# Cross-attention and expert layer on one core: the first pair's rows are loaded and normalised alone, and the other pairs' rows wait behind the output-weight folds

### What does this kernel compute?

```python
n = _layernorm(x)                                  # x: (16, 56, 128)
q = einsum('...i,hio->...ho', n, Wq); k = einsum('...i,hio->...ho', ctx, Wk)
v = einsum('...i,hio->...ho', ctx, Wv)             # ctx: (16, 1500, 128)
probs = softmax(where(mask, einsum('...ihj,...khj->...hik', q, k) / sqrt(56), -inf))
out = einsum('...hij,...jhk->...ihk', probs, v)    # heads of 64
x = x + out.reshape(..., 16 * 64) @ Wo
x = x + ffn(_layernorm(x))                         # self-attention and experts
```

### Which lines change?

The rows of pair 0 are loaded by transfers of their own, and normalised alone; the other seven pairs' rows are loaded behind the second half of the query and key weights, their statistics are taken right after pair 0 is turned, and the rest of their normalisation is spread over VectorE's score chunks 9, 12 and 15. Their transposes stand behind the last output-weight fold (chunk 18), and the copies out of PSUM stand there on ScalarE. The identity is loaded earlier. ScalarE and VectorE round the first query groups in front of the first keys. Keys of sequence 1 are split at chunks 17 and 20. Four of the matmuls on zeros are left out, and GpSimd waits for one normalised pair only.

```diff
--- before.py
+++ after.py
@@ -34,7 +34,7 @@
 MIDDLE, MH = M // MT, M % MT
 LOW = 32
 
-WARM = 18
+WARM = 14
 NA, LAG_E = 5, 4
 RMS_EPS = 1e-6
 SCALE_A = float(1.0 / DA ** 0.5)
@@ -110,6 +110,7 @@
 
 QUERIES_AT, QUERIES_SPLIT_AT = {1: 3}, {0: 2, 2: 3}
 WEIGHTS_FOLD_AT = (9, 12, 15, 18)
+KEYS_FIRST_AT = (17, 20)
 PROJECT_AT = (4, 5, 6, 7)
 HEADS_OUT = H // len(PROJECT_AT)
 
@@ -280,7 +281,7 @@
         routes = ((scores[1], scores[0]), misc)
 
 
-        s_x = sem("s_x")
+        s_x, s_x_rest = sem("s_x"), sem("s_x_rest")
         s_wqk, s_wvo, s_const = sem("s_wqk"), sem("s_wvo"), sem("s_const")
         s_set = sem("s_set")
         s_step, s_pool_step = sem("s_step"), sem("s_pool_step")
@@ -361,15 +362,22 @@
 
         @block.sync
         def _(sp):
+            def load_x(first, end, loaded):
+
+                sp.wait_ge(s_set, 1 if first == 0 else 2)
+                for half in range(2):
+                    sp.dma_start(x_rows[ROW2 * half:ROW2 * half + SQ, first:end, :],
+                                 t["x"].rearrange("(t two) q d -> two q t d", two=2)[half][:, first:end]) \
+                        .then_inc(loaded, 16)
+
             for part, loaded in enumerate((s_wqk, s_wqk2)):
                 sp.dma_start(w_q[:, part], t["wqT"][:, part]).then_inc(loaded, 16)
                 if part == 0:
-                    sp.wait_ge(s_set, 1)
-                    for half in range(2):
-                        sp.dma_start(x_rows[ROW2 * half:ROW2 * half + SQ, :, :],
-                                     t["x"].rearrange("(t two) q d -> two q t d", two=2)[half]).then_inc(s_x, 16)
+                    load_x(0, 1, s_x)
                 sp.dma_start(w_k[:, part], t["wkT"][:, part]).then_inc(loaded, 16)
-            sp.dma_start(ident[:], t["ident"]).then_inc(s_const, 16)
+                if part == 0:
+                    sp.dma_start(ident[:], t["ident"]).then_inc(s_const, 16)
+            load_x(1, PAIRS, s_x_rest)
 
             def load_keys(b):
                 if b:
@@ -509,7 +517,9 @@
                 half, j, n = u // NT, u % NT, UNITS * b + u
                 if j == 0:
                     pe.wait_ge(s_p, TILES * b + (TILES_OF[0], TILES)[half])
-                if n >= 2:
+                if n < 2:
+                    pe.wait_ge(s_xT_used, n + 2)
+                else:
                     pe.wait_ge(s_p_lo, n - 1)
                 for i in range(TILES_OF[half]):
                     slot = (TILES * b + TILES_OF[0] * half + i) % SLOTS
@@ -816,8 +826,6 @@
             for k in range(2):
                 pe.wait_ge(s_folded, k + 1)
                 fold_queries(0, k)
-            turn_x(1, 4)
-            turn_x(4, PAIRS)
             pe.wait_ge(s_folded, len(banks))
             fold_queries(0, 2)
             for d in range(CHUNKS):
@@ -826,6 +834,9 @@
                     fold_queries(0, QUERIES_AT[d])
                 if d in WEIGHTS_FOLD_AT:
                     fold_outputs(WEIGHTS_FOLD_AT.index(d))
+                if d == WEIGHTS_FOLD_AT[-1]:
+                    turn_x(1, 4)
+                    turn_x(4, PAIRS)
             for b in range(B):
                 step(b)
             for n in range(UNITS * B - LAG, UNITS * B):
@@ -1095,16 +1106,14 @@
                 if n == TURN_GATES_1:
                     take_gateT(1)
 
-            for g in FOLD_ORDER:
+            for g in FOLD_ORDER[0:2]:
                 take_weights(0, g)
-            for c in range(NCH):
-                split_keys(0, c)
-                if c < 2:
-                    take_queries(0, c)
-            for half in range(2):
-                act.wait_ge(s_xT, half + 2)
-                pairs = slice((1, 4)[half], (4, PAIRS)[half])
-                nc.scalar.copy(xnT[:, pairs, :], pT[half][:, D * (1 - half):4 * D]).then_inc(s_xT_used, 1)
+            take_queries(0, 0)
+            split_keys(0, 0)
+            take_queries(0, 1)
+            for c, g in enumerate(FOLD_ORDER[2:4]):
+                take_weights(0, g)
+                split_keys(0, c + 1)
             take_queries(0, 2)
             split_values(0, 0)
             take_queries(0, 3)
@@ -1115,8 +1124,13 @@
             take_weights(1, 0)
             for g in range(1, len(WEIGHTS_FOLD_AT)):
                 take_weights(1, g)
-                if g >= 2:
-                    split_keys(1, g - 2)
+                if g == 2:
+                    split_keys(1, 0)
+            for half in range(2):
+                act.wait_ge(s_xT, half + 2)
+                pairs = slice((1, 4)[half], (4, PAIRS)[half])
+                nc.scalar.copy(xnT[:, pairs, :], pT[half][:, D * (1 - half):4 * D]).then_inc(s_xT_used, 1)
+            split_keys(1, 1)
             for b in range(B):
                 step(b)
             take_output(B - 1, 1)
@@ -1140,7 +1154,8 @@
         @block.vector
         def _(dve):
 
-            nc.vector.memset(x_rows[:], 0.0).then_inc(s_set, 1)
+            for pairs in (slice(0, 1), slice(1, PAIRS)):
+                nc.vector.memset(x_rows[:, pairs, :], 0.0).then_inc(s_set, 1)
             chained = [0]
 
             def then(ins, *more):
@@ -1172,16 +1187,38 @@
                 then(nc.vector.tensor_scalar(nrm[:, 0, first:end], moments[:, first:end, 1], LN_EPS, None, ALU.add))
 
 
+            def moments_of(first, end):
+
+                then(*[nc.vector.bn_stats(stats[:, i, :], x_rows[:, i, :]) for i in range(first, end)])
+                variances(first, end)
+
+            def normal_x(first, end):
+
+                for i in range(first, end):
+                    nc.vector.tensor_scalar(xn[:, i, :], x_rows[:, i, :], moments[:, i, 0:1], nrm[:, 1, i:i + 1],
+                                            ALU.subtract, ALU.mult).then_inc(s_xn, 1)
+
             dve.wait_ge(s_x, 32)
-            then(*[nc.vector.bn_stats(stats[:, i, :], x_rows[:, i, :]) for i in range(PAIRS)])
-            variances(0, PAIRS)
-            rsqrt(nrm[:, 0, :], nrm[:, 1, :], nrm[:, 2, :])
-            for i in range(PAIRS):
-                nc.vector.tensor_scalar(xn[:, i, :], x_rows[:, i, :], moments[:, i, 0:1], nrm[:, 1, i:i + 1],
-                                        ALU.subtract, ALU.mult).then_inc(s_xn, 1)
-                if i == 2:
-                    dve.wait_ge(s_xT, 1)
-                    nc.vector.tensor_copy(xnT[:, 0, :], pT[0][:, 0:D]).then_inc(s_xT_used, 1)
+            moments_of(0, 1)
+            rsqrt(nrm[:, 0, 0:1], nrm[:, 1, 0:1], nrm[:, 2, 0:1])
+            normal_x(0, 1)
+            dve.wait_ge(s_xT, 1)
+            nc.vector.tensor_copy(xnT[:, 0, :], pT[0][:, 0:D]).then_inc(s_xT_used, 1)
+            dve.wait_ge(s_x_rest, 32)
+            moments_of(1, PAIRS)
+
+            def rest_of_x(part):
+
+                v, y, a = (nrm[:, k, 1:PAIRS] for k in range(3))
+                if part == 0:
+                    rsqrt_seed(v, y, a)
+                    newton(v, y, a)
+                if part == 1:
+                    newton(v, y, a)
+                    newton(v, y, a)
+                    normal_x(1, 3)
+                if part == 2:
+                    normal_x(3, PAIRS)
 
             def split_first_keys(b, c):
 
@@ -1474,10 +1511,11 @@
                             if FOLD_AT[k] == u:
                                 split_queries(b // 2 + 1, k)
 
-            for c in range(2):
+            split_queries(0, 0)
+            split_first_keys(0, 0)
+            split_queries(0, 1)
+            for c in range(1, NCH):
                 split_first_keys(0, c)
-                split_queries(0, c)
-            split_first_keys(0, 2)
             for d in range(CHUNKS):
                 mask_scores(0, d)
                 if d in QUERIES_SPLIT_AT:
@@ -1487,8 +1525,10 @@
                     join_minima(0, i)
                 if NCH < d <= FIRST + NCH and d % NCH == NCH - 1:
                     invert(0, d // NCH - 1)
-            for c in range(2):
-                split_first_keys(1, c)
+                if d in WEIGHTS_FOLD_AT[0:3]:
+                    rest_of_x(WEIGHTS_FOLD_AT.index(d))
+                if d in KEYS_FIRST_AT:
+                    split_first_keys(1, KEYS_FIRST_AT.index(d))
             for b in range(B):
                 step(b)
 
@@ -1745,7 +1785,7 @@
 
             for tile in (v_heads, v_ones):
                 nc.gpsimd.memset(tile[:], 0.0).then_inc(s_clear, 1)
-            pool.wait_ge(s_xn, PAIRS)
+            pool.wait_ge(s_xn, 1)
             for n in range(MASKS):
                 mask_bias(n)
             for i in range(TILES_OF[0]):
```

### Where does the old version spend its time?

How to read it: one execution, slowest core, us unless ns; L and a number is a source line. 1 busy time by engine, 2 the same in 40 slices (tenths; PEclk the granted TensorE clock), 3 DMA queues, 4 the chain that set the end, 5 groups by cost and what they waited for, 6 DMA issues and landing times. The chain is left out here.

```text
span 864.3 us, 15591 instructions
## 1 busy us (share of the span) xinstructions
PE 848.6 (98%) x5360; PEld 744.1 (86%) x5360; DVE 615.3 (71%) x1720; ACT 563.5 (65%) x1097; POOL 582.4 (67%) x518
## 2 busy tenths in 40 slices
PE   8999999999999999999999999999999999999997
PEld 7689898989898989888988998898989977968796
DVE  6677776777677767687768677777777667677654
ACT  4557675767476757675767576766766677765653
POOL 3856686767677668756875787577757775556554
PEclk9999999999999999999999999999999999999999
DMA  6340322031213031313021302121211040300000
GB/s 218 118 145 19 117 71 65 23 112 30 97 28 116 20 107 28 107 29 108 27 93 34 116 28 77 50 98 47 64 62 48 25 155 1 128 1 1 1 12 11
DMA packets 26771, 57.04 MB, mean 66 GB/s; under 512 B 3461, under 2 KB 20725, under 8 KB 26693
## 3 DMA queue, kind: packets, MB, share of 16 engines
q1 hardware_dynamic: 26692, 56.05, 19.8%
HBM read 55.58 MB, written 0.46 MB: 65 GB/s over the span
## 5 line engine op out<-in xcount | busy, mean ns | idle before, releaser
L1234 DVE TENSOR_TENSOR p_lo<-pT,p_hi 125x512 fp32r<-125x512 f32 (+1 forms) x384 | 239.0, 623 | 163.5 <-ACT p_hi L903 161.4
L903 ACT CAST p_hi<-pT 125x512 fp32r<-125x512 f32 (+1 forms) x384 | 204.1, 534 | 207.6 <-PE pT L516 205.0
L1664 POOL TENSOR_SCALAR p_rows<-p_rows,inv 128x1500 f32<-128x1500 f32 x112 | 170.8, 1526 | 148.9 <-DVE inv L1229 147.4
L1215 DVE CUSTOM_DVE_ANT_0 p_rows<-scores,bias_rows 128x500 f32<-128x500 f32 x336 | 224.6, 669 | 7.5 <-PE scores L505 7.5
L516 PEld LDWEIGHTS pT<-ident,p_rows 128*125 128x125 f32 x1344 | 196.0, 187 | 23.0 <-DVE p_lo L1234 8.5
L516 PE MATMUL pT<-ident,p_rows 128*125 128x128 f32 x1344 | 212.4, 274 | 1.6 <-DVE p_lo L1234 1.6
L1657 POOL TENSOR_SCALAR bias_rows<-raw_mask 128x1500 bf16<-128x1500 uint8 x112 | 162.6, 1452 | 23.4 <-DVE xn L1180 12.4
L894 ACT ACTIVATE p_rows<-p_rows,min_all 128x1500 f32<-128x1500 f32 x112 | 174.1, 1554 | 4.0 <-DVE min_all L1224 4.0
L503 PE MATMUL scores<-kT_hi,q_hi 128*128 128x500 f32 x336 | 158.6, 472 | 2.1 <-DVE kT_lo L1190 1.2
L531 PE MATMUL outT<-p_hi,v_hi 125*128 125x512 f32 (+1 forms) x384 | 147.2, 383 | 0.3 <-DVE p_lo L1234 0.3
L533 PE MATMUL outT<-p_hi,v_lo 125*128 125x512 f32 (+1 forms) x384 | 140.4, 366 | 0.0
(11 more groups left out here) (222 smaller groups left out, 1186.5 us busy)
## 6 DMA issues: line engine op xcount, KB each, us to landing
raw_mask<-in_mask SPq DMA_DIRECT2D x112, 187.5 KB, 2.4
raw_kT<-in_ctxT SPq DMA_DIRECT2D x16, 750.0 KB, 4.3
raw_v<-in_ctx SPq DMA_DIRECT2D x16, 750.0 KB
up_raw<-in_w_up SPq DMA_DIRECT2D x4, 896.0 KB, 4.9
down_raw<-in_w_down SPq DMA_DIRECT2D x4, 448.0 KB, 5.6
w_q<-in_wqT SPq DMA_DIRECT2D x2, 256.0 KB, 3.6
w_k<-in_wkT SPq DMA_DIRECT2D x2, 256.0 KB, 5.1
w_vo<-in_wvT SPq DMA_DIRECT2D x1, 512.0 KB, 4.5
```

The lines of the kernel that those rows point to most:

```text
L903: nc.scalar.copy(p_hi[n % NP][:, 0:cols], pT[n % 2][0:KT, 0:cols]).then_inc(s_p_hi, 1)
L1215: nc.vector.tensor_tensor_reduce(out=p_rows[n % SLOTS][:, c * CH:(c + 1) * CH], in0=scores[g % 2][0:TR, 0:CH], in1=bias_rows[mask % MASKS] ...
L1234: nc.vector.tensor_tensor(p_lo[n % NP][:, 0:cols], pT[n % 2][0:KT, 0:cols], p_hi[n % NP][:, 0:cols], ALU.subtract).then_inc(s_p_lo, 1)
L1664: nc.gpsimd.tensor_scalar(p[:], p[:], inv[:, n:n + 1], 1.0, ALU.mult, ALU.mult).then_inc(s_p, 1)
```

### How long did it take before?

| what | value |
|---|---|
| time, median of 3 runs | 865.61 us (865.3 to 867.42) |
| the profiled execution's own time | 866.1 us |
| its span in the profile | 864.3 us |
| mean granted TensorE clock | 0.998 |
| busy: PE, DVE, ACT, POOL | 98%, 71%, 65%, 67% of the span |
| PE busy, 12 to 18 us | 5.62 of 6.00 us, granted clock 0.72 |
| PE busy, 36 to 42 us and 42 to 48 us | 5.24 and 5.43 of 6.00 us |
| PE busy, 60 to 120 us | 60.00 of 60.00 us |

### Did it help?

The kernel now needs 0.93% more time.

The changed kernel takes 874.73 us (median of 4 runs, 873.06 to 876.08) against 866.51 us before (four runs; the table of the kernel before has three of them): the ratio is 1.0093, with a 95% interval of 1.0075 to 1.0111. It is slower by about 8 us. Its profiled execution took 873.06 us with a span of 871.3 us, 7.0 us more than the span before.

The account below looks back on a forecast made before the run. From about 48 us TensorE never rests, so the change can only shift the start of that steady part: -1.6 + 0.9 + 0.4 - 1.2 = -1.5 us, that is 864.1 us, with a range of 862.4 to 866.2 us.

Parts of the forecast that it names:

- TensorE never rests later, so only the start of the steady part counts: From about 48 us TensorE never rests; the change only shifts when that part begins and takes no work out.
- The first queries and the first score come about 2.7 us earlier: Start of kernel: with one pair's rows first, queries (12.40 us) and score (17.50 us) come about 2.7 us earlier.
- The values' transfer cuts the gain to 1.6 us: ScalarE's last query group waits behind the values (18.63 us); VectorE's last query split at about 19.7, not 21.32 us.
- the way to a slower end: Values' transfer lands over 2 us later, holding up ScalarE's last query group; 0.9 and 0.4 us still paid: 868.3 us.
- Seven transposes cost 0.9 us on TensorE: The seven other pairs' transposes come back later on TensorE, adding about 0.9 us, by four in 0.60 us.
- The wait of 1.22 us for the next keys goes: The wait of 1.22 us for the split keys of sequence 1 disappears, counted as -1.2 us.
- The remaining normalisation fills VectorE's idle time in the output-weight folds, with about 0.4 us too much: During the output folds; about 0.4 us too much at chunk 12, since five normalisations took 1.37 us.

### Why was the prediction wrong?

The main cause: eleven small VectorE operations and seven normalisations, all on SBUF tensors, were moved from a stretch in which GpSimd stood still to score chunks 9, 12 and 15, in which GpSimd works almost without a pause. All six small operations that were stretched there ended within about 0.05 us of the end of the GpSimd operation beside them. Rewritten with one tensor in PSUM, in the same places, they cost nothing that could be measured: the changed kernel then took 866.93 us, a ratio to the kernel before of 1.001 (0.9996 to 1.0024), instead of 874.73 us. A chain of twelve such operations put alone into the kernel before took it to 874.12 us with its tensors in SBUF and to 866.4 us with variance and scratch in PSUM.

Step by step:

- **TensorE never rests later, so only the start of the steady part counts.** This held. From the first turn of probabilities, the first transpose of the steady steps, to the end it was 823.55 us before and 822.66 us after.
- **The first queries and the first score come about 2.7 us earlier.** Less than that: the score came 1.91 us earlier (15.59 against 17.50 us), the queries 2.21 us.
- **The values' transfer cuts the gain to 1.6 us.** Wrong in size and, in the profile of the changed kernel, in cause. Only 0.43 us of the gain was left at score chunk 9. The values did land 1.24 us later than before (their first rounding started at 19.87 instead of 18.63 us), and I had named a late landing as the way to a slower end. But VectorE's three key splits, `tensor_tensor` with both inputs in SBUF, took 4.67 us beside GpSimd's first mask rows (2.93 us before), so that the first mask of scores came only 0.16 us earlier (18.30 against 18.46 us). From there to the last query split at 20.90 us VectorE had no pause longer than 0.13 us, so the late landing cost no more than about that here. Whether keeping the key splits away from GpSimd gives the 1.74 us back was not tried.
- **Seven transposes cost 0.9 us on TensorE.** About right: they took 0.99 us behind the last output-weight fold, and the next score started 0.74 us after their start (by four transposes in 0.60 us, seven would take 1.05 us).
- **The wait of 1.22 us for the next keys goes.** The part from the first turn to the end got 0.89 us shorter, and so it was in every variant that keeps the new place of those key splits (822.63 to 822.72 us in three further runs).
- **The remaining normalisation fills VectorE's idle time in the output-weight folds, with about 0.4 us too much.** This is the step that failed. I costed it from a stretch in which GpSimd had not begun: 0.17 us for a small operation and 1.37 us for five normalisations. At chunk 9, five operations took 3.83 us (27.32 to 31.15 us), and at chunk 12 six of them and two normalisations took 4.23 us (33.58 to 37.81 us), where the idle time was about 1.27 us. The stretch from the mask of chunk 9 to the first turn of probabilities grew from 13.60 to 21.92 us, and the transposes explain at most 0.99 us of that.

The last stage of the loss is on TensorE. It waited 2.70 us, until 32.02 us, for the mask of one chunk. From about 34 us to about 44.3 us its granted clock stood at 0.50 (its level of 1.2 GHz, from 2.4 GHz), and a second wait of 1.86 us fell into that time: an output-weight fold then took 2.07 instead of 1.16 us, and a score matmul 0.62 instead of 0.39 us. From the first score of chunk 15 to that of chunk 18, where it waited for nothing, TensorE took 6.05 us (38.54 to 44.59 us) instead of 3.69 us, so 2.36 us of the loss come from the lower clock alone. In the version with one tensor in PSUM the clock stayed at 1.00 through the stretch, which took 14.60 us.

The Trainium skill, page SBUF — State Buffer, section "Who interferes with whom", says that VectorE and GpSimd share a pair of ports that is held as an exclusive lock for a whole instruction, that a VectorE instruction with two SBUF inputs contends with a GpSimd instruction that reads SBUF, and that one with at most one SBUF input contends only in a two-port mode. The traces agree: a `scalar_tensor_tensor` on seven numbers took 1.37 us with all tensors in SBUF beside GpSimd and 0.17 us with one input in PSUM beside it, the mask of a chunk, with scores from PSUM, kept its 0.68 us, and a reciprocal with its one input in SBUF kept its 0.15 us.

The last fold's new neighbours are not to blame: with the other pairs normalised in front and GpSimd waiting for them, transposes and copies still behind the last fold, that stretch took 14.31 us. As a whole that version took 870.16 us: the work of all pairs stood ahead of its first score, which came at 20.00 instead of 15.59 us.

What the rest of the change is worth could not be told from zero by time. In the profiles it won 0.43 us ahead of chunk 9 (changed kernel), lost 1.00 us from there to the first turn (14.60 us with one tensor in PSUM, against 13.60 us before) and won about 0.9 us behind it.

### What carries over to other kernels?

Before you move VectorE work into its own idle time, look at what GpSimd does at that moment: a duration from a stretch in which GpSimd was idle need not hold beside it, and here a chain of tiny SBUF operations cost up to one GpSimd operation for each or every second step. Where such work must stand there, give each operation one PSUM operand (in the same place the chain cost 7.7 us more in SBUF than in PSUM, 874.12 against 866.4 us), or let GpSimd wait, and weigh what that delays. In a trace, look for operations of one shape with two durations, and compare the ends of the long ones with the ends of the other engine's operations. The kernel before had such a pair already: of its three key splits of one shape, the one that began ahead of GpSimd's mask rows took 0.67 us, and the two that began beside them took 0.96 and 1.30 us.

### What did the hardware show that I had not expected?

- A collision does not take a large operation: one on 7 elements per partition took 1.06 us instead of 0.17 us, and the single-input form (TENSOR_SCALAR from SBUF to SBUF) was held up like the forms with two inputs (1.02 and 1.38 us in the chain of twelve put into the kernel before). With its output in PSUM and its input still in SBUF that form kept 0.17 us beside GpSimd. The Trainium skill, page SBUF — State Buffer, section "Who interferes with whom", names `tensor_scalar` among those that can take the shared pair, and the trace agrees even at seven elements.
- A transfer of 750 KB landed at very different times: ScalarE began on the values at 18.63 us before, 19.87 us in the changed kernel and 24.41 us in one execution of the version with one tensor of each operation in PSUM, whose time was then 872.05 us against a median of 866.93 us.
